# One TensorE instruction loop over seven experts in place of seven written-out bodies (graph, expert and tree FFN kernel)

## The edit

TensorE's `range` over the first seven experts becomes a `Fori`. The body of one expert then stands once in TensorE's code and is run seven times, with a branch back between the runs. `e` is a register there, so that the values of the waits in `first` and `second` (`cut`, `active`, `lo_cut`, `y_free`) are computed from it at run time. The eighth expert's body stays written out behind the loop. The matmuls, their order and their waits stay the same.

```diff
             t.wait_ge(factor, 9)
-            for e in range(NE - 1):
+            with t.Fori(0, NE - 1) as e:
                 for s in range(STEPS):
                     second(e, s)
                     if s + 2 < STEPS:
```

## The program it belongs to

```python
DIM, DEPTH, MULT = (512, 3, 4)
E = 2 ** DEPTH
HID = MULT * DIM
...
b, s, dim = x.shape                      # 1, 1250, 512
flat_x = x.reshape(b * s, dim)
leaf_probs = _leaf_probs(flat_x, rw, rb)
h = jnp.einsum('nd,edh->neh', flat_x, w1) + b1[None]
h = jax.nn.gelu(h, approximate=False)
y = jnp.einsum('neh,ehd->ned', h, w2) + b2[None]
out = jnp.einsum('ned,ne->nd', y, leaf_probs)
```

## Baseline

| | |
|---|---|
| time, median of 3 runs | 2509.13 us (2508.55 to 2511.62) |
| profiled execution, its own time | 2508.55 us |
| its span in the trace | 2506.8 us |
| PE (TensorE matmul) busy | 2298.5 us, 92%, 13384 matmuls |
| PEld (weight loads, beside the matmuls) busy | 2224.4 us, 89% |
| VectorE busy | 1033.3 us, 41% |
| ScalarE busy | 701.1 us, 28% |
| GpSimd busy | 323.6 us, 13% |

### Profiler output for the unedited kernel

How to read it: one execution, slowest core, us unless ns; L and a number is a source line. 1 busy time by engine, 2 the same in 40 slices (tenths; PEclk the granted TensorE clock), 3 DMA queues, 4 the chain that set the end, 5 groups by cost and what they waited for, 6 DMA issues and landing times. The chain is left out here.

```text
span 2506.8 us, 34028 instructions
## 1 busy us (share of the span) xinstructions
PE 2298.5 (92%) x13384; PEld 2224.4 (89%) x13384; DVE 1033.3 (41%) x1695; ACT 701.1 (28%) x1204; POOL 323.6 (13%) x310
## 2 busy tenths in 40 slices
PE   3888886387989999999999999999999999999996
PEld 3777886366869999999999999999999999999996
DVE  7993346536362424324242432424233242423422
ACT  1335223064232222222222222222222222222221
POOL 1452000012001011101101110111111011101101
PEclk9998997598989999999999999999999999999998
DMA  1000201151020102102010210201011020101001
GB/s 65 2 2 1 68 1 49 47 189 52 34 77 2 68 1 78 34 34 78 1 67 6 72 34 34 78 1 67 13 65 34 34 78 1 67 17 61 34 1 41
DMA packets 73339, 105.93 MB, mean 42 GB/s; under 512 B 7219, under 2 KB 42499, under 8 KB 73211
## 3 DMA queue, kind: packets, MB, share of 16 engines
q1 hardware_dynamic: 68731, 100.37, 11.6%
q0 software_dynamic: 4480, 3.64, 0.5%
HBM read 95.08 MB, written 10.40 MB: 42 GB/s over the span
## 5 line engine op out<-in xcount | busy, mean ns | idle before, releaser
L1528 DVE TENSOR_TENSOR hidden_lo<-gelu,hidden_hi 128x416 fp32r<-128x416 f32 (+1 forms) x384 | 247.8, 645 | 1133.6 <-ACT hidden_hi L1596 1133.6
L1592 ACT ACTIVATE gelu<-psum,b1cols 128x416 f32<-128x416 f32 (+1 forms) x384 | 233.8, 609 | 1234.6 <-PE psum L475 1234.5
L473 PE MATMUL psum<-f_xT_hi,w_hi 128*128 128x416 f32 (+1 forms) x1536 | 543.2, 354 | 0.2 <-ACTq L1584 0.2
L473 PE MATMUL psum<-hidden_hi,w_hi 128*128 128x416 f32 (+1 forms) x1536 | 541.8, 353 | 1.4 <-DVE leaf_factors L1554 1.4
L474 PE MATMUL psum<-f_xT_lo,w_hi 128*128 128x416 f32 (+1 forms) x1536 | 542.0, 353 | 0.0
L475 PE MATMUL psum<-hidden_hi,w_lo 128*128 128x416 f32 (+1 forms) x1536 | 541.7, 353 | 0.0
L475 PE MATMUL psum<-f_xT_hi,w_lo 128*128 128x416 f32 (+1 forms) x1536 | 541.5, 353 | 0.0
L474 PE MATMUL psum<-hidden_lo,w_hi 128*128 128x416 f32 (+1 forms) x1536 | 539.2, 351 | 0.0
L1575 POOL TENSOR_TENSOR acc<-acc,y_scaled 128x416 f32<-128x416 f32 (+1 forms) x192 | 198.9, 1068 | 1544.8 <-DVE y_scaled L1519 1544.8
L473 PEld LDWEIGHTS psum<-f_xT_hi,w_hi 128*128 128x128 f32 x1536 | 290.1, 189 | 4.8 <-issue 1.9
L475 PEld LDWEIGHTS psum<-f_xT_hi,w_lo 128*128 128x128 f32 x1536 | 290.1, 189 | 4.2
(11 more groups left out here) (275 smaller groups left out, 1992.3 us busy)
## 6 DMA issues: line engine op xcount, KB each, us to landing
w_raw<-in_w SPq DMA_DIRECT2D x128, 512.0 KB, 4.1
expert_raw<-in_experts SPq DMA_DIRECT2D x8, 1024.0 KB, 5.8
leaf_all<-leaf_rows SPq DMA_DIRECT2D x8, 625.0 KB, 3.7
rows_by_place_d<-zero_rows SPq DMA_DIRECT2D x1, 2560.0 KB, 15.9
rows_by_place<-rows_by_place_d SPq DMA_DIRECT2D x5, 512.0 KB, 7.7
expert_results_d<-expert_results SPq DMA_DIRECT2D x16, 160.0 KB, 4.9
x_rows<-in_x SPq DMA_DIRECT2D x1, 2500.0 KB
out_rows<-x_rows SPq DMA_DIRECT2D x10, 250.0 KB
```

Source lines behind the costliest of these rows:

```text
L473: t.matmul(out, stat[0], mov[0], start=start, stop=False)
L1528: v.tensor_tensor(hlo[:, s % 4, 0:w], G[:, s % 3, 0:w], hhi[:, s % 4, 0:w].bitcast(F32), ALU.subtract).then_inc(lo_cut, 1)
L1592: a.activation(G[:, s % 3, 0:w], g.psum[:, 4 + s % 4, 0:w], ACT.Gelu, bias=g.b1cols[:, bass.ds(e * 16 + half * 8 + 2 * q + j, 1)]).then_in ...
```

## Measured

Run time went up by 0.78%.

The loop made the kernel slower: 2526.93 us median (2525.83 to 2534.54) against 2509.13 us, a ratio of 1.0078 with a 95% interval of 1.006 to 1.0094. The profiled execution of the kernel after has a span of 2522.4 us, 15.6 us more than before.

The account below looks back on a forecast made before the run. The prediction took TensorE, busy without a gap, to bound the stage, with register waits hidden and branches plus entry adding 7 x 0.4 = 3 us: 2509 + 3 = 2512 us, range 2507 to 2531.

Parts of the forecast that it names:

- likeliest case: Whole kernel: time stays within 0.2% of before, with 2512 us predicted; chance 0.55.
- nothing to gain: TensorE, 774 to 2350 us: busy without a gap, so shorter code has no idle time to remove; faster 0.04.
- the computed waits are free: TensorE's queue: register operations need 0.2 us a step, hidden by over 3 us to spare.
- the branch costs at most 3.3 us: TensorE's branch back, taken six times: at most about 3.3 us each, judged from ScalarE's and VectorE's waits.
- 0.4 us is left of each: TensorE's branches: instructions already sent cover most, leaving 0.4 us each; with the entry 7 x 0.4 = 3 us.
- the way to the other side: TensorE's queue isn't ahead, six branches each stand open 3.3 us: 20 us later, 2529 us; slower had chance 0.41.

## Review

### Why the prediction was right in the range but wrong in its likeliest case

**The main cause.** The kernel is slower because TensorE's loop body is too long to stay in its instruction memory, so that each of six branches back waits for code to be fetched from memory. That takes 4.8 to 5.3 us; 17 matmuls, 3.1 us of work, still run behind the start of each branch and cover a part of it; the 1.65 to 2.16 us left over are idle, 11.7 us in all. A lower clock behind three of the six adds some 4.5 us, and the restarts most of the rest of the 17.8 us. With half an expert as the body, 14 branches took 0.21 us each, no code was fetched between 850 and 2350 us, and the kernel took 2507.6 us against 2507.8 us of the one before.

**Held: nothing to gain.** The prediction said that TensorE is busy without a gap in this stage and that the loop can only add. No kernel with a loop came out faster beyond its interval.

**Held: the computed waits are free.** The prediction hid about 128 register-valued waits an expert behind the 0.19 us that a pair of weight load and matmul takes. The loop with half an expert as its body has such waits in 15 of 16 halves, each register operation on the line of the `lo_cut` waits took 0.032 us, and TensorE is idle for 0.0 of 1500 us there.

**Failed: the branch costs at most 3.3 us.** The prediction took this bound from ScalarE's and VectorE's idle times, because they branch back too and no wait of theirs is long. It was the wrong analogy: on TensorE a branch took 4.8 to 5.3 us. ScalarE's and VectorE's took 0.045 and 0.056 us, in rows that the trace of the kernel before already had, so there was no slow branch that their waits could have hidden. Between two branches their traces record 231 instructions each, and TensorE's 2395. That their code is still on hand is inferred from TensorE's short loop, and no run tested it on those engines.

**Failed: 0.4 us is left of each.** The prediction said that instructions already sent cover most of the branch. The mechanism was right: 17 matmuls ran on behind each branch. Its size was off, as 3.1 us of cover met 5 us of branch: the term of 7 x 0.4 = 3 us measured 11.7 us of idle time, and 17.8 us in all. The prediction's likeliest case was a time within 0.2% of before, at 2512 us; the measured 2526.93 us is 0.7% over before. It lies inside the range of 2507 to 2531 us because of the way to the other side that the prediction named: a queue that isn't ahead, so that six branches stand open for the whole 3.3 us, 2529 us. That number is near by luck. The queue was ahead as forecast; each branch was longer but partly covered, and with the lower clock that came to nearly the same.

**Left out: the weight loads.** The branch at the end of an expert falls where SyncE loads weights and the leaf row, with DMA engines 93% busy in the 3 us behind it. The code's packet started 2.4 to 3.0 us after the branch there, and 0.9 to 1.1 us after it where no weights were being loaded. With the loop turned by 12 steps, to such a quiet place, branches took 3.4 to 3.8 us, TensorE was idle for 1.6 us in all, and the kernel took 2511.01 against 2507.8 us. Turned by 24 steps, to the next loads, it took 2526.79 against 2511.24 us. So most of the loss is due to the weight loads beside the fetch: the median branch took 5.23 us beside them and 3.47 us without, and the 17 matmuls cover nothing of that difference. The fetch alone is nearly covered.

**Left out: the clock.** Behind three of the six idle times the granted clock was at 1.2 GHz for some microseconds, 1.5 us lost each time. In the kernel with the loop turned by 12 steps, whose idle times are 0.5 us and less, no such drop was seen. The share of the clock is read from the traces alone; no run separated it.

The Trainium skill (Runtime: NRT & Kernel Launch, section "Instruction fetch mechanics") says that a taken branch to code outside the window forces a fetch by DMA before execution goes on, and calls it a reason to unroll. The traces agree, with 4.8 to 5.3 us beside it where the body was a whole expert. In these runs the cost went by how far back the target lay (0.21 us over 1199 instructions) and by what else the DMA engines were doing (3.4 to 3.8 us where they were empty).

### What to carry to other kernels

Before a written-out body on a busy engine is made a loop, count its instructions (weight loads and matmuls both) and look at the branch rows of that engine's queue, not at waits of others. A body short enough to stay (1199 instructions here) costs nothing and saves code traffic, 43 packets against 106 of the written-out code; a longer one (2395) costs a fetch at each branch back and saved none (118). Lengths between the two weren't tried. Where a long body can't be avoided, put the branch where the DMA engines are idle; here that alone took the loss from 0.8% to 0.1%. The queue had 3.1 us of work at each branch in these runs; a branch with less to cover it wasn't tried.

Where the spans of two traces are compared, compare the stage by itself too: here the stages ahead hid 2.8 of the 18.1 us that the changed stage lost.

### What the hardware showed that was not expected

- One kind of branch had four prices on TensorE: 0.08 us when it isn't taken, 0.21 us to a target that is on hand, 3.4 to 3.8 us to one that must be fetched over empty DMA engines, and 4.8 to 5.6 us over busy ones.
- The first fetch of code behind a branch, 16 KB, takes only 0.9 to 1.4 us of transfer, but beside weight loads it starts later: 2.2 to 3.2 us after the branch, against 0.9 to 1.1 us without. The branch ends 1.4 to 1.5 us after it has landed, in both cases.
- Idle times of some 2 us had the clock at 1.2 GHz afterwards in places and not in others, and their length doesn't tell which. In the changed kernel it was low after 2.07, 2.13 and 2.16 us and not after another 2.07 us; with the loop turned by 24 steps it was low after 1.86 us and not after 2.39 us.
